# Tile rows scattered to DRAM in expert-slot order during attention; plain loads of expert tiles

**Profiler page.** How to read it: one execution, slowest core, us unless ns; L and a number is a source line. 1 busy time by engine, 2 the same in 40 slices (tenths; PEclk the granted TensorE clock), 3 DMA queues, 4 the chain that set the end, 5 groups by cost and what they waited for, 6 DMA issues and landing times.

```text
span 208.3 us, 6712 instructions
## 1 busy us (share of the span) xinstructions
PE 177.4 (85%) x2326; PEld 135.2 (65%) x2326; DVE 133.1 (64%) x533; ACT 102.9 (49%) x327; POOL 125.6 (60%) x203
## 2 busy tenths in 40 slices
PE   0679699999999999999999968349899999999770
PEld 0464276666677666677666757239798998878660
DVE  6532679898999999999999975342344444423220
ACT  2240435766876676776664612300556556555340
POOL 3353613544466787766575677607677777777751
PEclk9999999999999999999999997856999999999997
DMA  3226002213313223312233311002321221120000
GB/s 95 63 57 185 0 17 53 68 67 79 79 38 81 79 79 89 94 42 66 76 79 79 82 51 40 26 5 58 86 76 49 71 59 48 52 63 22 27 21 0
DMA packets 15209, 12.51 MB, mean 60 GB/s; under 512 B 3372, under 2 KB 12337, under 8 KB 15176
## 3 DMA queue, kind: packets, MB, share of 16 engines
q1 hardware_dynamic: 12904, 8.70, 15.7%
q0 software_dynamic: 1840, 3.19, 5.6%
q10 hardware_dynamic: 432, 0.20, 0.4%
HBM read 9.82 MB, written 3.64 MB: 65 GB/s over the span
## 4 chain that ended last, share of the span: by engine, by line
PE 73%; DVE 6%; issue 6%; POOL 3%; DMA 2%; ACT 1%; POOLq 1%; DVEq 0%
PE ps_S L930 11%; PE ps_PT L1087 9%; PE ps_O L987 8%; PE ps_PT L939 7%; PE ps_T L1068 5%; PE ps_QKV L1068 5%; PE ps_M L972 4%; PE ps_PT L866 3%; PE ps_S L919 3%; PE ps_T L1002 2%; PE ps_S L902 2%; DMA tok<-token_rows,idx 2%; PE ps_QKV L880 2%; PE ps_T L1040 2%; PE ps_QKV L883 2%
## 5 line engine op out<-in xcount | busy, mean ns | idle before, releaser
L466 POOL DMA_INDIRECT tok<-token_rows,idx x23 | 24.0, 1042 | 12.8 <-DVE idx L812 6.7
L491 ACT COPY probsT<-ps_PT 128x512 f32<-128x512 f32 x32 | 18.7, 586 | 25.8 <-PE ps_PT L939 25.8
L459 POOL DMA_INDIRECT out_dram<-res,idx x23 | 23.4, 1019 | 9.0 <-issue 5.2
L1087 PE MATMUL ps_PT<-w_sb,hidT 128*128 x184 | 25.0, 279 | 1.2 <-issue 1.0
L712 DVE TENSOR_REDUCE row_max<-ps_S 128x8 f32<-128x512 f32 x32 | 20.6, 684 | 7.9 <-PE ps_S L930 7.9
L445 POOL TENSOR_SCALAR place_hot<-place_row,chunk_rows,slot_f 128x128 f32<-128x128 f32 x16 | 13.5, 843 | 18.4 <-DVE chunk_rows L746 18.4
L560 ACT COPY tokT<-ps_S 128x128 f32<-128x128 f32 x23 | 6.1, 266 | 36.7 <-PE ps_S L1076 36.7
L930 PE MATMUL ps_S<-k_st,qT 32*64 32x256 f32 x256 | 23.0, 432 | 1.4
L1087 PEld LDWEIGHTS ps_PT<-w_sb,hidT 128*128 128x128 f32 x184 | 22.3, 191 | 2.2 <-issue 2.0
L384 POOL TENSOR_SCALAR veps<-mv 128x1 f32<-128x1 f32 x32 | 6.1, 192 | 25.7 <-DVE mv L703 12.3
L821 DVE COPY w_now<-w_sb 128x516 f32 x23 | 11.0, 480 | 16.2 <-issue 13.7
(11 more groups left out here) (165 smaller groups left out, 405.4 us busy)
## 6 DMA issues: line engine op xcount, KB each, us to landing
w_sb<-in_w_b_dram SPq DMA_DIRECT2D x8, 258.0 KB, 3.1
w_sb<-in_w_dram SPq DMA_DIRECT2D x8, 256.0 KB, 2.8
token_rows<-x_all SPq DMA_DIRECT2D x16, 66.0 KB, 1.6
cT<-in_ctx_T_dram SPq DMA_DIRECT2D x16, 64.0 KB, 1.9
token_rows<-x2n SPq DMA_DIRECT2D x16, 64.0 KB, 2.3
x_all<-in_x_dram SPq DMA_DIRECT2D x1, 768.0 KB, 5.1
tok<-token_rows,idx POOLq DMA_INDIRECT x23, 2.8
out_dram<-res,idx POOLq DMA_INDIRECT x23, 2.3
```

The lines of the kernel that those rows point to most:

```text
L459: nc.gpsimd.indirect_dma_start(out_rows, bass.IndirectOffsetOnAxis(ap=idx[:, j.n:j.n + 1], axis=0), res[j.of(4)][:], None, bounds_check=TO ...
L466: nc.gpsimd.indirect_dma_start(tok[j.of(RING)][:], None, rows_dram, bass.IndirectOffsetOnAxis(ap=idx[:, j.n:j.n + 1], axis=0), bounds_chec ...
L491: nc.scalar.copy(probsT[:, cols], ps_PT[:, cols]).then_inc(PT_read, 1)
L1087: nc.tensor.matmul(ps_Y[j.of(2)], hidT[j.of(2)][:, c * P:c * P + P], w2_sb[:, bass.ds(e, 1), c, :].rearrange("p o d -> p (o d)"), start=(c ...
```

**Starting point.**

| | before |
|---|---|
| median time of three runs | 208.77 us |
| the profiled execution's own time | 210.02 us |
| span of its trace | 208.3 us |
| busy: TensorE / VectorE / GpSimd / ScalarE | 85% / 64% / 60% / 49% |
| VectorE busy in 50 to 100 us | 47.98 us of 50 |
| GpSimd busy in 50 to 100 us / 180 to 200 us | 34.04 of 50 / 15.10 of 20 |
| place_hot (L445) / chunk_token (L447) on GpSimd, mean | 860 / 799 ns |
| gather of a tile (L466) / scatter of a tile (L459) on GpSimd, mean | 1042 / 1019 ns |
| small operation chunk_rows (L746) on VectorE, mean | 153 ns |
| stores to token_rows, from issue to landing, median | 1.6 and 2.3 us |
| bytes read / written in DRAM | 9.82 / 3.64 MB |

**Reference program.**

```python
x = x + tanh(g_xattn[0]) * attention(layernorm(x), ctx_1024, ctx_1024, mask)   # 16 heads, with output projection
h = layernorm(x)
logits = (h @ w_red) @ (wg / max(norm(wg), 1e-4)).T          # (2048, 8)
gates = softmax(logits);  e = argmax(gates)                   # one expert for each token
y = gelu(h @ w1[e] + b1[e], exact) @ w2[e] + b2[e]
x = x + tanh(g_ffn[0]) * gates[e] * y
```

**Patch.** Each token's slot now is a row of a DRAM array of 8832 rows of 133 floats (residual row, mean, variance, reciprocal deviation, scale, token number). Two experts share a bin of 17 tiles, one growing up from its start and one down from its end. ScalarE's queue fills the array with zeros in four transfers during steps 0 to 3. In each step GpSimd scatters one attention tile's rows to their slots. After all 16, SyncE loads the 23 expert tiles with plain transfers: the first tile of each expert from a constant place, the other 15 from a place in the plan. VectorE normalises the loaded rows again and turns the token column into the index of the output scatter. The first 8 expert tiles read w1 where it lies; the other 15 have it copied as before. The list products, the two one-hot operations and the gathers are gone. The fillers no longer wait for the plan, and are 80 instead of 66.

```diff
-    ROW = 2 * D + 4
+    EXTRA = NM - E
+    BIN_PAIR = NT + 1
+    EMPTY_ROWS = E // 2 * BIN_PAIR * P
+    ROWS = EMPTY_ROWS + P
+    MEAN, RSTD, SCALE, TOKEN = D, D + 2, D + 3, D + 4
+    ROW = D + 5
+    FILL_PIECES = 21
+    FILL = ROWS * ROW // P // FILL_PIECES
...
-        expert_steps = Steps(NM, ahead=1, behind=1)
-        expert_scatters = Steps(NM, ahead=GATHER_AHEAD, behind=0)
-
-
-        WARM_AT_END, WARM_BEHIND_SCORES, WARM_FOR_PROJECTIONS, WARM_BEFORE_EXPERTS = {-2: 4, -1: 4, 0: 4}, 4, 4, 66
...
+        WARM_AT_END, WARM_BEHIND_SCORES, WARM_FOR_PROJECTIONS, WARM_BEFORE_EXPERTS = {-2: 4, -1: 4, 0: 4}, 4, 4, 80
         LD_QKV, LD_GATE, LD_EXPERTS, CONSTS = 3 * 16, 3 * 16, NT * 16, 5
-        TABLE_TILES = {NT + 1: range(0, 6), NT + 2: range(6, 12), NT + 3: range(12, 14), NT + 4: range(14, 15), NT + 5: range(15, NT)}
+        FILLS = {0: (0, 6), 1: (6, 11), 2: (11, 16), 3: (16, FILL_PIECES)}
...
+        def row_column(t, first, end):
+
+            return x2_all[:, bass.ds(t.n, 1), first:end].rearrange("p o d -> p (o d)")
+
+        def w1_of(j):
+
+            return w1_sb[:, j.n] if j.n < E else w1_now[j.of(2)]
...
-                t = step.tile(-4)
-                if t:
-                    sp.wait_ge(x2n_done, t.n + 1)
-                    sp.dma_start(rows_dram[bass.ds(t.n * P, P), 0:D], x2n[t.of(2)][:]).then_inc(x2n_stored[t.of(2)], 16)
-                t = step.tile(-6)
-                if t:
-                    sp.wait_ge(scale_done, t.n + 1)
-                    sp.dma_start(rows_dram[bass.ds(t.n * P, P), D:ROW],
-                                 x2_all[:, bass.ds(t.n, 1), :].rearrange("p o c -> p (o c)")).then_inc(x2_stored, 16)
...
+            sp.wait_ge(rows_stored, NT * 16)
+            for n in range(NM):
+                j = Tile(n)
+                if n < E:
+                    first = n // 2 * BIN_PAIR * P if n % 2 == 0 else (n + 1) // 2 * BIN_PAIR * P - P
+                else:
+                    if n == E:
+                        sp.wait_ge(plan_ready, 2)
+                    sp.wait_ge(res_ready, n - RING + 1)
+                    first = sp.value_load(plan[0:1, 1, n - E:n - E + 1], min_val=0, max_val=EMPTY_ROWS)
+                sp.dma_start(tok[j.of(RING)][:], rows_dram[bass.ds(first, P), :]).then_inc(loaded[j.of(RING)], 16)
...
                 t = step.tile(-6)
                 if t:
-                    pool.wait_ge(rows_found, t.n + 1)
-                    nc.gpsimd.tensor_scalar(place_hot[:, t.n, :], place_row[:], chunk_rows[:, 0:1], slot_f[:, 0:1],
-                                            ALU.add, ALU.is_equal).then_inc(place_ready, 1)
-                    nc.gpsimd.tensor_scalar(chunk_token[:, t.n, :], chunk_row[:], chunk_up[:, 0:1], token_under[:, t.n:t.n + 1],
-                                            ALU.is_equal, ALU.mult).then_inc(index_ready, 1)
+                    pool.wait_ge(slot_ready, t.n + 1)
+                    pool.wait_ge(scale_done, t.n + 1)
+                    if not t.follows(1):
+                        pool.wait_ge(rows_clear, len(FILLS) * 16)
+                        pool.wait_ge(tokens_ready, 1)
+                    nc.gpsimd.indirect_dma_start(rows_dram, bass.IndirectOffsetOnAxis(ap=slot[:, t.n:t.n + 1], axis=0),
+                                                 row_column(t, 0, ROW), None,
+                                                 bounds_check=ROWS - 1, oob_is_err=False).then_inc(rows_stored, 16)
...
-            def gathers_and_scatters(step):
-                j = step.tile(0)
-                if j:
-                    pool.wait_ge(res_ready, j.n + 1)
-                    nc.gpsimd.indirect_dma_start(out_rows, bass.IndirectOffsetOnAxis(ap=idx[:, j.n:j.n + 1], axis=0),
-                                                 res[j.of(4)][:], None,
-                                                 bounds_check=TOKENS - 1, oob_is_err=False).then_inc(res_out[j.of(RING)], 16)
-                j = step.tile(GATHER_AHEAD)
-                if j:
-
-                    pool.wait_ge(idx_ready, j.n + 1)
-                    nc.gpsimd.indirect_dma_start(tok[j.of(RING)][:], None, rows_dram,
-                                                 bass.IndirectOffsetOnAxis(ap=idx[:, j.n:j.n + 1], axis=0),
-                                                 bounds_check=TOKENS - 1, oob_is_err=False).then_inc(gathered[j.of(RING)], 16)
-
-            expert_scatters.run(gathers_and_scatters)
+
+            for n in range(NM):
+                j = Tile(n)
+                pool.wait_ge(idx_ready, j.n + 1)
+                pool.wait_ge(res_ready, j.n + 1)
+                nc.gpsimd.indirect_dma_start(out_rows, bass.IndirectOffsetOnAxis(ap=idx[:, j.n:j.n + 1], axis=0),
+                                             res[j.of(4)][:], None,
+                                             bounds_check=TOKENS - 1, oob_is_err=False).then_inc(res_out[j.of(RING)], 16)
...
+                if step.base in FILLS:
+                    first, end = FILLS[step.base]
+                    act.wait_ge(zeros_ready, 1)
+                    act.dma_start(rows_dram.rearrange("r c -> (r c)").rearrange("(p k c) -> p k c", p=P, c=FILL)[:, first:end, :],
+                                  zeros[:].unsqueeze(1).to_broadcast([P, end - first, FILL])).then_inc(rows_clear, 16)
...
                 if t2:
                     dve.wait_ge(stats2_done, t2.n + 1)
-                    nc.vector.bn_aggr(mv2[:], stats2[:]).then_inc(mv2_done, 1)
+                    nc.vector.bn_aggr(row_column(t2, MEAN, MEAN + 2), stats2[:]).then_inc(mv2_done, 1)
...
-                    nc.vector.tensor_scalar(chunk_up[:], slot_f[:], 1.0 / P, ROUND, ALU.mult, ALU.add).then_inc(chunk_found, 1)
+                    nc.vector.scalar_tensor_tensor(out=slot[:, tr.n:tr.n + 1], in0=slot_f[:], scalar=-1.0, in1=slot_f[:],
+                                                   op0=ALU.mult, op1=ALU.max).then_inc(slot_ready, 1)
...
-                if tr:
-                    dve.wait_ge(chunk_found, tr.n + 1)
-                    nc.vector.tensor_scalar(chunk_rows[:], chunk_up[:], ROUND, float(P), ALU.subtract, ALU.mult).then_inc(rows_found, 1)
...
-                        dve.wait_ge(x2n_stored[t2.of(2)], t2.turn(2) * 16)
-                    nc.vector.tensor_scalar(x2n[t2.of(2)][:], x2, mv2[:, 0:1], rstd2[:, 0:1],
+                    nc.vector.tensor_scalar(x2n[t2.of(2)][:], x2, row_column(t2, MEAN, MEAN + 1), row_column(t2, RSTD, RSTD + 1),
...
-
-            dve.wait_ge(table_done, NT)
-            nc.vector.tensor_scalar(slot_token[:, 0:CHUNKS], ps_S[:, 512:512 + CHUNKS], float(TOKENS), None, ALU.add).then_inc(table_read, 1)
             then(nc.vector.tensor_scalar(tiles_up[:], ps_O[0:1, 0:E], float(1 << 23), None, ALU.add))
-            then(nc.vector.tensor_scalar(tiles_of[:], tiles_up[:], -float(1 << 23), None, ALU.add))
+            then(nc.vector.tensor_scalar(tiles_of[:], tiles_up[:], -float((1 << 23) + 1), 0.0, ALU.add, ALU.max))
+            nc.vector.tensor_copy(per_expert[:, 1], tiles_of[:])
...
+            then(nc.vector.tensor_tensor(past[:], tiles_to[:].unsqueeze(1).to_broadcast([1, EXTRA, E]),
+                                         iota_j[:].unsqueeze(2).to_broadcast([1, EXTRA, E]), ALU.is_le))
+            then(nc.vector.tensor_tensor(past_parts[:], past[:].unsqueeze(1).to_broadcast([1, 4, EXTRA, E]),
+                                         per_expert[:].unsqueeze(2).to_broadcast([1, 4, EXTRA, E]), ALU.mult))
+            then(nc.vector.reduce_sum(sums[:], past_parts[:], AX_X))
+            nc.vector.tensor_scalar(plan[:, 0], sums[:, 0], float(E - 1), None, ALU.min).then_inc(plan_ready, 1)
+
+            then(nc.vector.scalar_tensor_tensor(out=chunk_now[:], in0=iota_j[:], scalar=1.0, in1=sums[:, 1], op0=ALU.add, op1=ALU.subtract))
+            then(nc.vector.scalar_tensor_tensor(out=chunk_signed[:], in0=sums[:, 3], scalar=1.0, in1=chunk_now[:], op0=ALU.add, op1=ALU.mult))
+            then(nc.vector.tensor_tensor(chunk_now[:], chunk_signed[:], sums[:, 2], ALU.add))
+            nc.vector.tensor_scalar(plan[:, 1], chunk_now[:], float(P), None, ALU.mult).then_inc(plan_ready, 1)
...
+                j = step.tile(2)
+                if j:
+                    rows = tok[j.of(RING)]
+                    dve.wait_ge(loaded[j.of(RING)], (j.turn(RING) + 1) * 16)
+                    if j.follows(3):
+                        dve.wait_ge(tokT_done, j.n - 2)
+                    nc.vector.tensor_scalar(tok_n[j.of(3)][:], rows[:, 0:D], rows[:, MEAN:MEAN + 1], rows[:, RSTD:RSTD + 1],
+                                            ALU.subtract, ALU.mult).then_inc(tok_normal, 1)
+                    nc.vector.tensor_scalar(idx[:, j.n:j.n + 1], rows[:, TOKEN:TOKEN + 1], float(TOKENS), None, ALU.add).then_inc(idx_ready, 1)
                 j = step.tile(1)
-                if j:
-
-                    if j.follows(2):
+                if j and j.n >= E:
+
+                    if j.n >= E + 2:
```

(115 more changed lines are left out.)

35 lines of the change are left out of this document (13 added, 22 removed).

**Effect.** New time over old: 0.9397, so faster.

The changed kernel takes 196.66 us (median of four runs, 196.21 to 197.14); the kernel before took 209.65 us in the same comparison. The ratio is 0.9397 with a 95% interval of 0.9328 to 0.9466, so the kernel is about 6% faster. The profiled execution took 196.3 us and its trace spans 194.6 us, against 208.3 us before: 13.7 us less.

The account below looks back on a forecast made before the run. Three stretches were taken to bound the kernel: last attention steps, routing to first expert product, expert stage. 8.5 us (2.5 included), 3 and 1 for steady attention sum to 12.5, so 196.3; predicted 196.5 us, range 192.5 to 201.5.

Parts of the forecast that it names:

- The last attention steps: Attention's end: two batches of list products, 2.70 and 1.53 us, no longer precede transposes of tiles 14 and 15; 2.5 us.
- From routing to the first expert product: Last routing to first expert product: fillers follow the count at once, rows ready near 136; 8.5 us earlier, 2.5 included.
- The expert stage: Expert tiles: without GpSimd's gathers, 23 tiles at TensorE's 2.25 us take 51.8 us against 54.8; 3 us less.
- Steady attention: Attention, 50 to 100 us: VectorE, 96% busy, loses one small operation per tile; GpSimd swaps list operations for a scatter; 1 us.
- The way to end slower: 16 attention steps: zero fill and scatters stretch each by 0.9 us, 14 us, about 210.5 us; chance of slower 0.05.

**Why the prediction was right, and where a term was not.**

**The measured outcome.** The time fell from 209.65 to 196.66 us, inside the range of 192.5 to 201.5 and 0.2 us above the 196.5 forecast. Part of that closeness is luck: the forecast started from 208.77 us, and the kernel before took 0.9 us more in the comparison, so the saving was forecast at 12.3 us and measured at 13.0. The main cause is that work in series between the last routing and the expert stage went away (9.5 of the 13.7 us by which the traces differ lie ahead of the first expert product), together with GpSimd's gathers in that stage. With three things put back into the changed kernel (16 products of the list's shape in the last attention steps, TensorE's wait for the plan ahead of the fillers, 16 gathers on GpSimd) it took 208.19 us: 11.5 us more than the changed kernel, and 0.9881 of the kernel before in the same comparison, so about four fifths of the gain were gone again. What allows this is the rows' place: each tile's rows go to their experts' slots during attention, so the first eight expert tiles lie at constant places and need neither list nor plan.

**The last attention steps, forecast 2.5 us: right in its mechanism, 0.4 short of it.** The prediction said that TensorE's list products, 2.70 and 1.53 us in front of two transposes, held up the last tiles, so that the transpose of tile 15 would start near 126.5 instead of 129.1 us. It started at 126.21, and the last rank products at 129.00 instead of 131.54: 2.54 us. But 0.47 of this was there at attention's last reciprocal, ahead of the list products, so these steps gave 2.1 us. Such products put back alone took the kernel to 200.73 us; that is more than they gave, since their second batch took 2.86 us at a granted clock of 0.50. In the chain of the changed kernel GpSimd's scatter of an earlier tile now stands in front of the last tile's normalising, which can account for the missing 0.4 us, though no run took it out:

```profile
122.75 0.12 DVE x_all L764
122.99 0.75 issue
123.73 1.03 POOL token_rows L460
...
125.11 0.58 POOL x_all L398
```

The scatter waited for the scale (L764, done at 122.87), and GpSimd could begin the power for the last tile's normalising (L398) only behind it. The prediction had this wait as a way to end slower in all steps; it is on the chain in the last ones.

**From routing to the first expert product, forecast 8.5 us with the 2.5 of the last steps included: right in its mechanism, a microsecond short.** The prediction said that TensorE no longer waits for list and plan ahead of its fillers, and that the rows get ready beside the fillers. The fillers were forecast to start at 129.5 and started at 129.51. The rows were forecast to be ready near 136, through a scatter of 1.0 us, 2.3 us of landing and about 2 us of load; they were, at 135.70, and where that chain was the last to end the trace shows 2.35 and 1.85 us. Mis-sized was the fillers' duration: 80 at 98 ns are 7.8 us, and they took 6.51, or 81 ns each. The 98 ns were a mean of the kernel before at a granted clock of mostly 0.50. The windows show the clock (each line: stretch, its length, busy time of each engine with the count of instructions, granted clock, DMA share, GB/s). Before:

```profile
139.00:141.00 2.00, 2.00 (x20) 2.00 (x21) 0.31 (x2) 0.00 (x0) 0.00 (x0) 0.50 0.00 0
...
143.00:145.00 2.00, 2.00 (x26) 2.00 (x25) 0.60 (x3) 0.00 (x0) 1.68 (x2) 0.64 0.50 129
```

After:

```profile
131.00:133.00 2.00, 2.00 (x22) 2.00 (x20) 1.86 (x6) 0.00 (x0) 0.88 (x1) 0.50 0.24 68
133.00:135.00 2.00, 2.00 (x34) 2.00 (x33) 0.37 (x3) 0.00 (x0) 0.00 (x0) 0.88 0.18 41
```

A clock of 0.50 is 1.2 GHz and 1.00 is 2.4 GHz. Before, the fillers ran from 138.93 us on and the clock came back between 143 and 145, so nearly all of them ran at 1.2 GHz; after, they ran from 129.51 on and it came back between 133 and 135 us, so that many of the 80 ran at 2.4 GHz. The Trainium skill, page "TensorE: Matmul & The Clock Gate", section "Wait — 56ns, not 53.3ns?", gives 107 ns from one product of 128 columns to the next at the low clock and 56 at the high one; means of 98 ns where the low clock ruled and 81 ns where it held for part of the time lie between. Two runs come close to the ends: 40 fillers, all at a granted clock of 0.50, took 4.45 us or 111 ns each, and with the list's products put back 80 fillers at 1.00 took 4.64 us or 58 ns each. So the first expert product came at 136.50 and not at 137.5, and the stretch gave 9.5 us. Of these, TensorE's wait for the plan is worth 3.6 us, shown by putting it back alone: the kernel then took 199.89 us and its first expert product came at 140.12. The other 3 us of this wait were for the list: before, the one-hot matrices of the last two tiles, four operations of 0.8 us on GpSimd, stood between the last routing and the count. That is read from the chain; no run put them back.

**The expert stage, forecast 3 us: right in its mechanism, over a microsecond short.** The prediction said that GpSimd's gather and scatter of 1.02 us each, with gaps, need more than TensorE's 2.25 us a tile. Sixteen gathers put back into the changed kernel brought GpSimd to 1.335 us from one transfer to the next without a pause, 2.65 us for a pair, and the kernel to 200.83 us. The term was small because it took the 200.79 us of the chain for the last tile's result; that one is of tile 21, and the last is at 202.04. From the first expert product to the last result the stage took 56.07 us before and takes 52.36, 3.7 us less; from there to the end, which the prediction left out, it is 0.5 us less again.

**Steady attention, forecast 1 us from a small VectorE operation less for each tile: this step failed.** It read VectorE's 96% busy as the limit. In the same 50 us, from 50 to 100, TensorE was busy for 49.30 before, and the chain of waits is TensorE's in every step, before:

```profile
74.51 0.32 PE ps_S L919 x2
...
80.69 0.32 PE ps_S L919 x2
```

and after:

```profile
74.01 0.32 PE ps_S L913 x2
...
80.20 0.32 PE ps_S L913 x2
```

The products that open a step come 6.18 and 6.19 us apart, with and without that operation. From the second to the last of the 16 reciprocals it is 82.38 us before and 82.42 after. All but 0.04 us of the chain of such a step is TensorE's, so an operation off VectorE buys nothing. The trace of the changed kernel is 0.55 us ahead from the first reciprocal on; what that is worth stands at the end of this section.

**The way to end slower, 210.5 us because the zero fill and GpSimd's wait in the scatter stretch every attention step: it did not happen.** The fill raised the DMA engines' busy share in 25 to 30 us from 0.01 to 0.80, and the step of 6.19 us did not stretch. GpSimd's wait for the late scale did not stretch it either, since GpSimd is not on the chain of a steady step.

**Misses cancelled.** The forecast of 196.5 us came out so close also because what steady attention and the last steps did not give (1.4 us) was given by the fillers' clock and the expert stage (2.1 us). The 0.5 us at the first reciprocal is not safely the change's: it is there in the traces of the changed kernel and its five variants, and in four of these six it is lost again in the next step, in part or wholly.

**What to carry to other kernels.**

Where a data-dependent order must be known before a stage can start, write each piece to its place as soon as its place is known, and keep the first pieces of the next stage at constant places; then planning runs beside work that does not need it. To price such a change, count what runs in series between the last producer and the first consumer, and look for the second chain close behind: here fillers and loads ended 0.3 us apart, and with half the fillers the first expert product came no earlier (136.54 against 136.50 us). And a busy share of 96% didn't make VectorE the limit here; what the limit is, the chain of waits over one steady step shows.

**What the runs showed of the hardware that was not expected.**

- Freed time can be lost to TensorE's clock. With the fillers moved ahead of the wait for the plan, so that they ended two microseconds before the rows were there, the kernel before ran its first expert tiles at a granted clock of 0.50, eight products in 2.05 us instead of 1.13; with 40 fillers instead of 80 the changed kernel did so for one tile (2.08 us) and took 197.62 us.
- Eighty fillers took 6.51 us in the changed kernel where 66 took 6.47 in the kernel before, since the clock came back at different places in the two rows of fillers; a mean duration taken from one does not hold for the other.
- A fill of 4.7 MB beside attention, with a DMA share between 0.69 and 1.03 in the profile from 25 to 50 us, cost no more than about 0.7 us. In four of six traces of the changed kernel and its variants the second attention step was 0.3 to 0.7 us longer than in the kernel before (5.31 to 5.69 us between the first two reciprocals against 4.98), while the fill ran. Whether the fill does that was not tried.
